# A two-layer decoder: ones by ScalarE, value projections placed earlier, a fifth unit buffer

## The edit

- `parts` has five unit buffers in place of four (`PARTS`), in all attention stages.
- In both self stages the first 8 value tiles (`AHEAD`) stand behind unit 8 (unit 10 with rotary), in front of the first maxima, in two other PSUM banks; TensorE goes on to the maxima when all 8 have been copied. The other 8 stay where all 16 were.
- In the second self stage ScalarE copies the values instead of VectorE: the first 8 behind the high part of unit 9, the others after all units. In the first self stage and the cross stages VectorE keeps them.
- In the second self stage the ones in `k_stack` are written by ScalarE at the end of the expert stage, as six copies of `ones`, not by GpSimd's memsets. GpSimd keeps the memset of `va`.

```diff
+AHEAD = 8
-PARTS = 4
+PARTS = 5
...
@@ TensorE, attention
+                def value_tile(t, bank):
+                    if t >= 2:
+                        pe.wait_ge(s["vev"], o["vev"] + t - 1)
+                    for k in range(KD):
+                        lhs = ctx_t[:, k, t * L:(t + 1) * L] if a.cross else xn_t[:, k, t * P:(t + 1) * P]
+                        mm = pe.matmul(ps[0:a.krows, bank, 0:D], lhs, wts["v"][:, k, :],
+                                       start=(k == 0), stop=(k == KD - 1))
+                    mm.then_inc(s["vpj"], 1)
...
                     if a.rope and u >= 1:
                         rotate(a, s, o, u - 1)
+                    if u == a.early + 2 * a.rope and not a.cross:
+                        for t in range(AHEAD):
+                            value_tile(t, 5 + t % 2)
+                        pe.wait_ge(s["vev"], o["vev"] + AHEAD)
                     if u >= a.early + 2 * a.rope:
                         max_items(done[0] + a.fill)
...
-                for t in range(nv_t):
+                for t in range(0 if a.cross else AHEAD, nv_t):
...
@@ ScalarE, attention
+                def take_values(t, bank):
+                    act.wait_ge(s["vpj"], o["vpj"] + t + 1)
+                    act.activation(va[:, t, 0:H * VW].rearrange("p (h n) -> p h n", n=VW)[:, :, 0:DH],
+                                   ps[:, bank, 0:D].rearrange("p (h n) -> p h n", n=DH), ACT.Copy)\
+                       .then_inc(s["vev"], 1)
...
                         if u:
                             high_part(u - 1)
+                        if u == a.early + 2:
+                            act.wait_ge(s_pool0, pool_marks(a))
+                            for t in range(AHEAD):
+                                take_values(t, 5 + t % 2)
...
+                if not a.bias:
+                    for t in range(AHEAD, NT):
+                        take_values(t, t % 2)
@@ ScalarE, experts
+                act.wait_ge(m["y"], 2 * E_)
+                for i in range(6):
+                    p = 32 + HALF * (i % 2)
+                    act.activation(k_stack[i // 2][p:p + 32, :, :].rearrange("p j (c n) -> p (j c) n", n=P),
+                                   ones[p:p + 32, :].unsqueeze(1).broadcast_to([32, 2 * S // P, P]), ACT.Copy)\
+                       .then_inc(s_ones, 1)
@@ VectorE, attention: take_values(t, bank) copies only where a.bias
+                    if u == a.early and not a.cross:
+                        for t in range(AHEAD):
+                            take_values(t, 5 + t % 2)
                     if u >= a.early:
                         max_items(done[0] + a.fill)
...
@@ GpSimd
-                        for i in range(6):
+                        for i in range(6 if n == 0 else 0):
...
@@ SyncE, load
                         if first == 0:
                             sp.wait_ge(s_pool0, pool_marks(a))
+                            if a.rope:
+                                sp.wait_ge(s_ones, 6)
```

More of the change, by code:

```diff
@@ L167, in pool_marks @@
 def pool_marks(a):
-    return {0: 7, 1: 8, 3: 15, 4: 16}[a.index]
+    return {0: 7, 1: 8, 3: 9, 4: 10}[a.index]
 def weight_loads(a):
@@ L422, in decoder_kernel @@
         s_pool0 = sem("s_pool0")
+        s_ones = sem("s_ones")
         ev = sem("dve_order")
@@ L597, in attention @@
                 nv_t = B if a.cross else NT
-                for t in range(nv_t):
-                    if t >= 2:
-                        pe.wait_ge(s["vev"], o["vev"] + t - 1)
-                    elif t == 0:
+                for t in range(0 if a.cross else AHEAD, nv_t):
+                    if t in (0, AHEAD):
                         pe.wait_ge(s["pj_act"], o["pj_act"] + len(units(a)))
[L603 to L607, removed]
+                    value_tile(t, t % 2)
                     max_items(done[0] + a.fill)
@@ L1202, in split, with take_values @@
                        .then_inc(s["split"], 1)
+                def take_values(t, bank):
+                    if a.bias:
+                        dve.wait_ge(s["vpj"], o["vpj"] + t + 1)
+                        dst = va[0:a.krows, t, 0:H * VW].rearrange("p (h n) -> p h n", n=VW)[:, :, 0:DH]
+                        src = ps[0:a.krows, bank, 0:D].rearrange("p (h n) -> p h n", n=DH)
+                        dve.tensor_tensor(dst, src, wts["bv"][0:a.krows, :].rearrange("p (h n) -> p h n", n=DH), ALU.add)\
+                           .then_inc(s["vev"], 1)
                 nu = len(units(a))
@@ L1219, in attention @@
                                           1.0))
[L1220 to L1228, removed]
+                for t in range(0 if a.cross else AHEAD, B if a.cross else NT):
+                    take_values(t, t % 2)
                     max_items(done[0] + a.fill)
@@ L1520, in _ @@
                         pool.memset(va[:, :, :], 1.0).then_inc(s_pool0, 1)
-                        for i in range(6):
-                            pool.wait_ge(s_pool0, 8 * (n // 3) + i + 1)
+                        for i in range(6 if n == 0 else 0):
+                            pool.wait_ge(s_pool0, i + 1)
                             p = 32 + HALF * (i % 2)
```

## What the kernel has to compute

```python
x = x + _L0_attn_ref(_layernorm(x), ...)    # self stage 1: ternary weights, biases
x = x + _L0_xattn_ref(_layernorm(x), ctx_1024, ...)
x = x + _L0_ffn_ref(_layernorm(x), ...)     # eight experts
x = x + _L1_attn_ref(_layernorm(x), ...)    # self stage 2: rotary, no biases
...
q, k, v = (proj(Wq), proj(Wk), proj(Wv))    # 16 heads of 16
q, k = _apply_rope(q, k, cos, sin)
scores = jnp.einsum('bhqd,bhkd->bhqk', q, k) / jnp.sqrt(jnp.float32(dk))
attn = jax.nn.softmax(scores, axis=-1)
out = jnp.einsum('bhqk,bhkd->bhqd', attn, v)
```

## Baseline

| what | us |
|---|---|
| time, median of 3 runs | 1887.86 |
| the profiled execution's time | 1896.17 |
| its span | 1894.0 |
| TensorE busy | 1516.7 (80%) |
| VectorE busy | 1180.9 (62%) |
| ScalarE busy | 875.2 (46%) |
| GpSimd busy | 302.3 (16%) |
| GpSimd's `va` memset, second self stage | at 896.49, 3.93 |
| GpSimd's six `k_stack` memsets there | at 900.47, 11.22 in all |
| the normalising of `x` there, 16 operations of VectorE | at 902.55, 12.84 in all |
| first projection there | at 918.64 |
| VectorE, maxima of two items (three chunks) | 1.82 |
| VectorE, copy of one value tile | 0.41 |

### Its profile

The page is one execution under the profiler, slowest core; times in us unless marked ns, Lnnn a source line. Parts: engine busy times, 40 slices in busy tenths (PEclk is TensorE's granted clock), DMA queues, the critical chain, the costliest instruction groups (busy, mean ns, idle before and its releaser), DMA issues.

```text
span 1894.0 us, 23511 instructions
## 1 busy us (share of the span) xinstructions
PE 1516.7 (80%) x8319; PEld 825.8 (44%) x8319; DVE 1180.9 (62%) x2186; ACT 875.2 (46%) x1301; POOL 302.3 (16%) x362
## 2 busy tenths in 40 slices
PE   1799999998736882993779999999876873879898
PEld 1243333333523372882334333333352362767566
DVE  7378888996685461113777899988375483545333
ACT  1315777777422621221312777777732620557222
POOL 3000111100001103004740000001001103633300
PEclk7768999999966975997877999999996985989999
DMA  4740366600017232531380222220049227887200
GB/s 156 173 105 1 79 138 135 132 2 2 1 45 161 37 112 80 167 117 56 87 212 1 35 35 35 35 35 2 1 116 202 37 50 227 259 236 219 64 22 22
DMA packets 126979, 171.89 MB, mean 91 GB/s; under 512 B 22903, under 2 KB 92523, under 8 KB 126736
## 3 DMA queue, kind: packets, MB, share of 16 engines
q1 hardware_dynamic: 111440, 138.60, 30.9%
q0 software_dynamic: 15424, 31.80, 5.3%
HBM read 100.73 MB, written 69.29 MB: 90 GB/s over the span
## 4 chain that ended last, share of the span: by engine, by line
PE 55%; DVE 23%; issue 7%; DMA 7%; ACT 4%; POOL 2%; SPq 2%; POOLq 0%; DVEq 0%; ACTq 0%
PE ps L627 13%; DVE arena L1139 12%; PE ps L574 11%; PE ps L649 4%; PE ps L749 3%; PE ps L760 3%; PE ps L863 3%; PE ps L586 3%; PE ps L840 3%; PE ps L795 2%; ACT arena L969 2%; PE ps L605 2%; PE ps L803 2%; DMA arena<-leaf_in 2%; PE ps L494 1%
## 5 line engine op out<-in xcount | busy, mean ns | idle before, releaser
L1139 DVE TENSOR_REDUCE arena<-ps 128x2 f32<-128x1024 f32 (+2 forms) x800 | 675.2, 886 | 134.3 <-PE ps L574 79.7
L969 ACT ACTIVATE arena<-ps 128x1024 f32<-128x1024 f32 (+1 forms) x576 | 558.8, 1023 | 257.6 <-PE ps L649 255.7
L574 PE MATMUL ps<-k_stack,q_stack 48*128 48x512 f32 x1024 | 316.7, 496 | 64.6 <-DVE arena L1139 39.2
L627 PE MATMUL ps<-arena 128*32 128x512 f32 x2304 | 316.8, 622 | 4.0 <-ACT norm L961 2.5
L574 PEld LDWEIGHTS ps<-k_stack,q_stack 48*128 48x128 f32 x1024 | 129.0, 193 | 364.1 <-DVE arena L1139 309.6
L649 PE MATMUL ps<-q_stack,k_stack 50*128 50x512 f32 x1024 | 254.7, 436 | 5.9 <-ACT arena L969 3.5
L1579 POOL DMA_DIRECT2D q_stack<-arena x128 | 66.0, 522 | 741.1 <-DVEq L1168 717.7
L649 PEld LDWEIGHTS ps<-q_stack,k_stack 50*128 50x128 f32 x1024 | 128.8, 190 | 51.1 <-ACT arena L969 33.6
L494 PE MATMUL ps<-ident,norm 128*128 128x128 f32 x192 | 43.8, 393 | 109.0 <-DVE norm L1079 108.2
L627 PEld LDWEIGHTS ps<-arena 128*32 128x32 f32 x2304 | 46.2, 109 | 93.6 <-issue 69.2
L494 PEld LDWEIGHTS ps<-ident,norm 128*128 128x128 f32 x192 | 34.4, 214 | 116.3 <-issue 108.1
(11 more groups left out here) (223 smaller groups left out, 2015.8 us busy)
## 6 DMA issues: line engine op xcount, KB each, us to landing
arena<-in_moe_w SPq DMA_DIRECT2D x16, 1024.0 KB, 7.9
q_stack<-q_parts SPq DMA_DIRECT2D x192, 64.0 KB, 5.6
k_stack<-k_parts SPq DMA_DIRECT2D x96, 128.0 KB, 6.2
leaf_in<-arena POOLq DMA_DIRECT2D x3, 4096.0 KB, 17.2
arena<-q_parts SPq DMA_DIRECT2D x96, 128.0 KB, 4.8
arena<-leaf_in SPq DMA_DIRECT2D x45, 256.0 KB, 3.7
leaf_out<-arena SPq DMA_DIRECT2D x45, 256.0 KB, 2.8
q_parts<-arena SPq DMA_DIRECT2D x16, 512.0 KB, 9.3
```

The lines of the kernel that those rows point to most:

```text
L574: mm = pe.matmul(ps[:, bank + c - first, :], queries(a, gi, j, False, qc * CH + qt * P, P), keys(a, gi, j, False, kc * CH, CH), start=True ...
L627: mm = pe.matmul(ps[32 * j:32 * j + 32, 4, :], va[:, t, h * VW:h * VW + 32], probs[n % 2][:, j, :], start=(kt == 0), stop=(kt == a.ktiles ...
L969: act.activation(probs[n % 2][0:a.krows, 2 * pr:2 * pr + 2, :], ps[0:a.krows, 2 * pr:2 * pr + 2, :], ACT.Exp, scale=scale)\
L1139: dve.tensor_reduce(dst, src, AX.X, ALU.max).then_inc(s["mfree"], 1)
```

## Forecast, written ahead of the run

TensorE and VectorE were taken to share the bound around the change. 1888 - 7 (memsets) - 6 (first self stage) + 2 (second) gave about 1877 us, a fifth buffer perhaps another microsecond less; expected 1876 us, range 1861 to 1890.

## On the chip

New time over old: 1.0173, so slower.

The changed kernel takes 1930.12 us, the median of 4 runs (1913.16 to 1941.99), beside 1892.0 us for the kernel before (1885.28 to 1906.48): slower, ratio 1.0173, 95% interval 1.0113 to 1.0233. The profiled execution is the quickest of the four, so its span of 1910.7 us stands only 16.7 us above the 1894.0 us of the profile before; the others have spans of 1919.4, 1937.2 and 1940.2 us at mean granted clocks of 0.883, 0.875 and 0.874, where the profiled one has 0.888. The kernel before was profiled in a run of 1896.17 us, 4 us above its median.

The account below looks back on a forecast made before the run.

Parts of the forecast that it names:

- The memsets gone from beside the second self stage's normalisation: Ahead of the second self stage's projections: normalising no longer runs beside GpSimd's memsets, about 7 us saved.
- Eight rounds of a value tile and three maxima chunks: Run-in before each self stage's main loop: eight rounds leave, -24 us in the first stage, -21 us in the second.
- The spill of early value tiles: First self stage: eight value tiles fit TensorE's 12 us wait for loads, with perhaps 2 us spilled.
- The second stage's first maxima: Second self stage: value copies wait for the fifth store, so tiles end near 964 us, maxima began at 954: +10 us.
- The value copies taken off VectorE: Second self stage: VectorE no longer copies the values, which returns about 3 us.
- the price of the chunks in the main loops: Each self stage's main loop: 24 chunks move in, eight times 1.82 us of VectorE at 90% busy, +16 us.
- The strongest way to slower: Half-clock stretch slides from value phase into main loops, some 11 us lost per stage, about 1899 us; slower over 0.5%: 0.09.

## Looking back

### Why the prediction was wrong

The forecast was 1876 us, faster; the kernel took 1930.12 us in the median, beside 1892.0 us before (ratio 1.0173, 1.0113 to 1.0233), so it is slower. Most of the forecast's terms came out close to their size:

- The memsets gone from beside the second self stage's normalisation were to return 7 us. The stretch in front of that stage's first projection became 7.5 us shorter.
- Eight rounds of a value tile and three maxima chunks, taken out of each run-in, were to save 24 and 21 us. The first main loop began 24.6 us earlier; between the second stage's first maxima and its loop 20.7 us went, 2 of them by the value copies below. The spill of early value tiles expected in the first stage, 2 us, did not show (first maxima at 79.3 us, before at 79.1).
- The second stage's first maxima were to come 10 us later, because ScalarE takes the early values only behind a high part that waits until the fifth store of a unit has landed and its buffer is free. They came 10.3 us later against its first projection.
- The value copies taken off VectorE were to return about 3 us in the second stage. About 2 us show, at one place: TensorE's wait of 2.24 us for VectorE's last copy, in front of the loop's first score, is gone. The rounds themselves are as long as in the kernel before, 3.15 us each at half clock, with 1.33 us of VectorE's time idle.

The step that failed is the price of the chunks in the main loops, put at +16 us for each loop, eight times 1.82 us of VectorE at 90% busy. The loops grew by 27.1 us (308.3 to 335.4) and 31.6 us (318.6 to 350.2): 58.7 us where 32 were set down. These 26.7 us are nearly all of the distance from the -12 us of the forecast to the +16.7 us of the profiled span. **This is the main cause of the slower time:** the maxima that stood between eight of the value tiles did not go ahead with the tiles, but into loops that VectorE already filled to 90%, and there the 24 chunks cost more (27.1 and 31.6 us) than the whole rounds, value tiles included, had cost in the run-in (24.6 and 20.7 us). Three runs show it. With four maxima items instead of two behind each later value tile, and the rest of the change kept, the loops were back at 311.0 and 312.9 us, and the kernel took 1897.52 us. With only the 24 chunks moved in the kernel before, its loops grew to 335.6 and 355.2 us, and the kernel took 1953.39 us. With VectorE reducing half of each chunk, the changed kernel's loops fell to 294.1 and 303.5 us, though TensorE did all its work: it is VectorE's time for the chunks that lengthens them.

The 16 us were about the right size for the work alone: where both kernels ran at full clock in the first loop, the changed one's steps took 1.0525 times as long, 16.2 us for the whole loop. What the price lacked is the clock. The first loop ran at a granted clock of 1.00 before and at 0.97 after, the second at 0.95 with pieces of 20 us at 0.83, that is, with a third of the piece at 1.2 in place of 2.4 GHz. By subtraction that leaves some 11 us of the first loop's growth to the clock, of which 6 us can be seen in one stretch of 80 us, at 0.91 in place of 1.00. In the second loop, from 1060 to 1320 us, the kernel before ran at 1.00 and the changed one at 0.95, and the steps took 189.76 / 168.86 = 1.124 times as long; if the chunks' work weighs the same there as in the first loop, some 16 us of these 260 are the clock's. Against that, the loop before had lost time at its own start, where 25 us ran at 0.52 and VectorE did 13.4 us of work. These shares are estimates from the pace of the steps; no run held the clock and moved the chunks.

The strongest way to slower was given as a half-clock stretch that slides from the run-in to the start of the loops, 11 us in each stage, 1899 us in all (at VectorE's 90%, 13.4 us of work in 25 is a loss of 10 us rather than 11). The size was close in the first stage, but the form was mostly another: the first loop's start did run low (0.82 from 127 to 152 us), but the second began at full clock, and its clock fell later, in pieces all along the loop.

The profiled run explains 16.7 us of the difference; the median is 38 us above. The profile before was taken 4 us above its median. The other three runs of the changed kernel have lower mean clocks, 0.874 to 0.883 against 0.888, and longer spans in the same order, which fits more time at the lower clock; this is argued and not shown.

The early tiles themselves did not pay either. Without them, with ScalarE's copies and ones and the fifth buffer, the kernel took 1876.3 us beside 1887.04 us for the kernel before in the same runs, ratio 0.9945 (0.9915 to 0.9974), and the memsets that left the normalisation account for some 7 us of it. (That this is the forecast time is chance: it is another kernel.) With the early tiles and the maxima put back it took 21 us more than that; 11 us of it is the later first maxima of the second stage.

### What to carry to other kernels

When work leaves a phase, look at what was interleaved with it, and price that at its new place by the engine that is full there; an engine that is busy 90% of a loop may well set its pace, and halving that engine's work in one run shows it. Here the fuller loops also lost clock, so a price taken at full clock was too low. Moving writes off GpSimd from beside VectorE's work in SBUF gave 7 us here without a cost that the traces show; it would be worth a change of its own, which was not run alone.

### What the runs showed of the hardware

GpSimd's memsets made VectorE's 128 x 256 operations beside them take 1.83 us instead of 0.33 us. Not every operation was hit: beside the same memsets a TENSOR_TENSOR of 128 x 16 took 0.17 us, as without them, but a TENSOR_SCALAR of that size 0.87 us, without them 0.17. ScalarE's writes of the same ones, 11.57 us in all, fell into a gap and hindered nothing that the traces show.

TensorE's granted clock fell in a loop that had no long pause. The waits view of TensorE in the second loop, 1045 to 1320 us, names the wait, its total in us, how often it came and the longest; first after, then before:

```profile
PE ps L576 <- DVE arena L1167: 22.9, 35, 0.9
```

```profile
PE ps L574 <- DVE arena L1139: 16.2, 32, 0.6
```

The longest wait for VectorE is 0.9 us, and the total rose from 16.2 to 22.9 us. The Trainium skill, page "TensorE: Matmul & The Clock Gate", section "A second HAM failure mode: psum-queue depth-cycling", tells of a kernel whose TensorE idles shortly but often between groups of matmuls, so that its clock swings between the two levels. The trace fits that in part, with pieces at 1.00 and at 0.83 in turn. But the waits alone do not tell where the clock falls. In the changed kernel's first loop, from 160 to 380 us, the same view has

```profile
PE ps L576 <- DVE arena L1167: 17.6, 29, 0.9
```

which is 8% of the time, as in the second loop, and there the clock stayed at 1.00. It also fell, to 0.95 and 0.94 over the loops, when TensorE was given more work and was busy 93% and 92% of them, as in the loops before. What exactly lets the clock fall stays open.

The first stage's run-in, which ran at half clock from 109 to 152 us before, ran at 1.00 from 100 to 140 us in the run without early tiles. The number of buffers alone does not decide that: from 109 to 127 us the changed kernel and the one with its maxima put back, with five buffers, ran at 0.50, and the kernel before with its chunks moved, with four, at 1.00. Whether the same kernel differs there from run to run was not tried.
